# Two Mamba blocks as one stream of 32 chunks, their step sizes and weights prepared inside the MLP block

### Which function is being tuned?

```python
# layer 0, its last part
h = x_in + attn_out
h = _layer_norm(h, ln_agg_g, ln_agg_b)
mlp = jax.nn.relu(h @ W1 + b1) @ W2 + b2
x1 = _layer_norm(mlp + h, ln_out_g, ln_out_b)

# layer 1: along rows ("mh") and along columns ("mv")
def _mamba2(u, in_w, conv_w, conv_b, dt_bias, A_log, D, norm_w, out_w):
    zxbcdt = u @ in_w.T
    z, xBC, dt = ...                                  # 512, 640 and 8 columns
    xBC = silu(_dwconv_causal(xBC, conv_w, conv_b))   # 4 taps
    dt = softplus(dt + dt_bias)
    dA = exp(dt * -exp(A_log))
    # step: h = h * dA_t + (dt_t * x_t) * B_t;  y_t = C_t . h
    y = (ys + x * D) * silu(z)
    y = y * rsqrt(mean(y * y) + 1e-05) * norm_w
    return y @ out_w.T
h = concatenate([h1, h2])    # rows; v the same on the transposed grid
out = concatenate([v, h]) @ fc_w.T + fc_b
```

### What does the change do?

The MLP block transposes each chunk of its output two chunks later, multiplies it with the dt columns of both directions, and keeps raw dt in SBUF; GpSimd splits the projection weights of both directions there, and the softplus and decays of the rows' first half are made between its chunks. Its hidden banks are used in the order 2, 3, 0, 1, and its loops are unrolled. One Mamba block then takes 32 chunks, the first 16 by rows, the others by columns; a column chunk adds the rows' result, loaded again. The decays have one buffer instead of two, the scan's result is multiplied in place, and the squares are written over silu(z).

```diff
--- before.py
+++ after.py
...
+class Carried:
+    def __init__(self, nc, ctx):
+        t_ = Tools(nc, ctx, "dt")
+        n = TOK // P
+        self.win_hi = [t_.sb(f"win_hi{d}", [P, KT, DT0], F32R) for d in range(2)]
+        self.win_lo = [t_.sb(f"win_lo{d}", [P, KT, DT0], F32R) for d in range(2)]
+        self.raw = [t_.sb(f"raw{d}", [P, n, NH]) for d in range(2)]
+        self.dt = [t_.sb(f"dt{d}", [P, n, NH]) for d in range(2)]
+        self.step = {s: t_.sb("dt_" + s, [P, n, NH]) for s in ("x", "e", "u", "d", "lnu", "r")}
+        self.dtb, self.nega = [[t_.sb(f"{v}{d}", [P, NH]) for d in range(2)] for v in ("dtb", "nega")]
...
+def block_mlp(nc, x, attn_dram, W, x1, mamba, carried):
...
+            def load_win(d):
+                need(sp, win_split, 2 * KT * d)
+                sp.dma_start(win[:, :, :], mamba[d]["in_wT"][:, 0:DT0].rearrange("(k p) n -> p k n", p=P))\
+                    .then_inc(win_loaded, 16)
...
+                pool.wait_ge(win_loaded, 16 * d + 16)
+                for k in range(KT):
+                    pool.tensor_copy(carried.win_hi[d][:, k], win[:, k]).then_inc(win_split, 1)
+                pool.wait_ge(win_split, 2 * KT * d + KT)
...
+                    pool.tensor_tensor(carried.win_lo[d][:, k], win[:, k], carried.win_hi[d][:, k], ALU.subtract)\
+                        .then_inc(win_split, 1)
...
+            def turn_x1(c):
+                pe.wait_ge(o_ready, c + 1)
+                pe.wait_ge(hid_ready, FT * min(c + 2, NCHUNK))
+                need(pe, rows_copied, c)
+                need(pe, raw_copied, 2 * c)
+                for k in range(KT):
+                    for t in range(TT):
+                        mm = pe.transpose(HID_[k][:, t * P:(t + 1) * P], o[c % 2][:, t, k * P:(k + 1) * P], ident[:, :])
+                    mm.then_inc(x1_turned, 1)
+            def rows_of_dt(c):
+                if c == 0:
+                    pe.wait_ge(wdt_loaded, 32)
+                pe.wait_ge(x1T_copied, 2 * c + 2)
+                for k in range(KT):
+                    for t in range(TT):
+                        mm = pe.matmul(HID_[0][t * 32:(t + 1) * 32, 0:P], wdt[:, k, :], x1T[:, k, t * P:(t + 1) * P],
+                                       start=(k == 0), stop=(k == KT - 1))
+                mm.then_inc(rows_done, 1)
+            def turn_rows(c):
+                pe.wait_ge(rows_copied, c + 1)
+                pe.transpose(HID_[1][:, 0:P], raw_rows[:, :], ident[:, :]).then_inc(raw_done, 1)
...
+            def mlp(c, u):
                 pe.wait_ge(hT_ready, 2 * c + 2)
-                for m in range(FT):
-                    need(pe, hid_ready, FT * (c - 1) + m + 1)
+                for i, m in enumerate(ORDER):
+                    need(pe, hid_ready, FT * (c - 1) + i + 1)
+                    if c >= 2 and m == 0:
+                        pe.wait_ge(rows_copied, c - 1)
+                    if c >= 2 and m == 1:
+                        pe.wait_ge(raw_copied, 2 * (c - 1))
                     for k in range(KT):
                         mm = pe.matmul(HID_[m][:, :], w1[:, k, m * P:(m + 1) * P], hT[u][:, k, :],
                                        start=(k == 0), stop=(k == KT - 1))
                     mm.then_inc(hid_done, 1)
+                    if i == 0:
+                        rows_of_dt(c - 2)
+                    if i == 1:
+                        turn_rows(c - 2)
...
+            for c in range(NCHUNK):
+                if c + 1 < NCHUNK:
+                    times_wo(c + 1, 1 - c % 2)
+                turn_x1(c - 2)
+                mlp(c, c % 2)
+            for c in (NCHUNK - 2, NCHUNK - 1):
+                turn_x1(c)
+                rows_of_dt(c)
+                turn_rows(c)
...
+            for c in range(NCHUNK):
+                copy_x1T(c - 2)
+                relu(c, c % 2)
+                if c + 1 < NCHUNK:
+                    copy_hT(c + 1, 1 - c % 2)
                 root(1, c)
...
+                if c == 11:
+                    act.wait_ge(x_ready, 1)
+                    act.activation(step_["e"][:, 0:HN, :], step_["e"][:, 0:HN, :], ACT.Exp, scale=-1.0).then_inc(e_ready, 1)
+                if c == 13:
+                    act.wait_ge(u_ready, 1)
+                    act.activation(step_["lnu"][:, 0:HN, :], step_["u"][:, 0:HN, :], ACT.Ln).then_inc(ln_ready, 1)
...
+            act.wait_ge(prod_ready, 1)
+            act.activation(step_["u"][:, 0:HN, :], step_["u"][:, 0:HN, :], ACT.Exp)
...
+                if c == 10:
+                    dve.wait_ge(raw_copied, NCHUNK)
+                    dve.tensor_tensor(s["x"], raw[0][:, 0:HN, :], per_head(dtb[0], HN), ALU.add).then_inc(dt_chain, 1)
+                    dve.wait_ge(dt_chain, 1)
+                    dve.scalar_tensor_tensor(out=s["e"], in0=s["x"], scalar=-1.0, in1=s["x"],
+                                             op0=ALU.mult, op1=ALU.max).then_inc(x_ready, 1)
...
+            front(0, 0)
+            for c in range(NCHUNK):
+                if c + 1 < NCHUNK:
+                    front(c + 1, 1 - c % 2)
+                back(c, c % 2)
+                softplus(c)
...
+        ALL = 2 * NCHUNK
...
-        dAb = [sb(f"dAb{u}", [P, PAIR, NH * L]) for u in range(2)]
+        dAb = sb("dAb", [P, PAIR, NH * L])
         inj = sb("inj", [P, PAIR, NH, L])
-        decay = sb("decay", [P, PAIR, NH * L])
-        S = sb("S", [P, PAIR, NH, L])
-        y, sq = sb("y", [P, CT, CHUNK]), sb("sq", [P, CT, CHUNK])
+        S = sb("S", [P, PAIR, NH * L])
+        y = sb("y", [P, CT, CHUNK])
...
-                    need(sp, scanned, PAIR * (c - 1))
+                if c < ALL:
+                    need(sp, scanned, PAIR * c)
...
+            for d, w in enumerate(W2):
+                sp.dma_start(cw[d][:], w["conv_w"]).then_inc(w_loaded, 16)
+                sp.dma_start(cb[d][:], w["conv_b"]).then_inc(w_loaded, 16)
+            for d, w in enumerate(W2):
+                for dst, src in ((out_w[d], w["out_w"].rearrange("(k p) n -> p k n", p=P)),
+                                 (fcw[d], w["fc_wT"].rearrange("(k p) n -> p k n", p=P)),
+                                 (dskip[d][:, :], w["D"]), (normw[d][:, :], w["norm_w"])):
+                    sp.dma_start(dst, src).then_inc(out_w_loaded, 16)
+                if d == 0:
+                    load_x1(1)
+                    sp.dma_start(bias[:, :], w["fc_b"].partition_broadcast(P)).then_inc(out_w_loaded, 16)
+                    sp.wait_ge(first_ready, 1)
+                    store_decay(0, 0, HN)
+                    sp.wait_ge(dA_stored, 16)
+                    load_decay(0)
+            sp.dma_start(dt_dram[2].rearrange("(n p) h -> p n h", p=P), raw[1][:, :, :]).then_inc(raw_stored, 16)
+            load_x1(2)
...
+            def turn_first_decay():
+                pe.wait_ge(first_zeroed, 2)
+                for g in range(HN // 16):
+                    mm = pe.transpose(G_[:, g * P:(g + 1) * P], step_of_dt["u"][:, g * 16:(g + 1) * 16, :]
+                                      .rearrange("p n h -> p (n h)"), ident[:, :])
+                mm.then_inc(first_turned, 1)
...
-            if cols:
-                turn_x1(0)
-                pe.wait_ge(win_split, 4)
-                for i in range(NG):
-                    group(0, i)
-            else:
-                for c in range(NPRO + 2):
-                    if c < NPRO:
-                        turn_prologue(c)
-                    if c == 2:
-                        turn_x1(0)
-                        pe.wait_ge(wdt_loaded, 32)
-                    if c >= 2 and c <= NPRO + 1:
-                        if c == 2:
-                            raw_rows_of(0)
-                        if c - 1 < NPRO:
-                            raw_rows_of(c - 1)
-                        turn_rows(c - 2)
...
-            fold()
-            for k in range(-1, NCHUNK):
-                if k >= 0 and k + 1 < NCHUNK:
+            turn_first_decay()
+            turn_x1(0)
+            for i in range(NG):
+                group(0, i)
+            fold(0)
+            for k in range(-1, ALL):
+                if k >= 0 and k + 1 < ALL:
                     for i in range(NG):
                         group(k + 1, i)
                 if k >= 0:
                     y_products(k)
                 for n, (_, _, _, first) in enumerate(PARTS):
-                    if not cols and first is not None and k == first + 6:
+                    if k == first + 6:
                         pe.wait_ge(z_silued, CT * (k + 2))
                         turn_decay(n, PR_[2])
-                if k + 1 < NCHUNK:
+                if k + 1 < ALL:
                     turn_x(k + 1)
-                    if k == -1 and not cols:
-                        pe.wait_ge(dAT_ready, 1)
+                    if k == -1:
+                        pe.wait_ge(first_ready, 1)
                     products_of_b_c(k + 1)
...
-                    need(dve, s_ready, PAIR * c)
+                    dve.wait_ge(dAb_loaded, 32 * (c + 1))
```

(171 more changed lines are left out.)

488 lines of the change are left out of this document (162 added, 326 removed).

### What does the profiler show before the change?

One profiled execution on the slowest core, in us unless ns is written; L12 is line 12 of the kernel. 1 busy time (PEld: TensorE's weight loads), 2 busy tenths in 40 slices (PEclk: granted clock), 3 DMA queues, 4 the chain that ended last, 5 costly groups with the idle time before them and its releaser, 6 DMA issues. The chain is left out here.

```text
span 2679.5 us, 42034 instructions
## 1 busy us (share of the span) xinstructions
PE 2115.2 (79%) x16504; PEld 1397.5 (52%) x16504; DVE 2078.8 (78%) x2344; ACT 1196.7 (45%) x1877; POOL 969.6 (36%) x494
## 2 busy tenths in 40 slices
PE   8992664666666666664999967999999959999998
PEld 7882642111111111112676645777777747777776
DVE  3332686999999999995788855888888848888886
ACT  2222784545544445442222214555555425554553
POOL 1110216999999999994000000111112111112111
PEclk9997887999999999998999978999999979999999
DMA  5656431122122122102223244132222142333341
GB/s 196 226 204 140 97 64 20 24 38 35 22 40 35 21 41 35 20 18 83 63 79 94 71 145 96 47 90 74 65 64 68 41 130 56 104 85 80 89 102 33
DMA packets 330095, 203.11 MB, mean 76 GB/s; under 512 B 235456, under 2 KB 311744, under 8 KB 325312
## 3 DMA queue, kind: packets, MB, share of 16 engines
q1 hardware_dynamic: 321216, 167.13, 25.7%
q0 software_dynamic: 8704, 33.56, 3.2%
HBM read 132.71 MB, written 67.90 MB: 75 GB/s over the span
## 5 line engine op out<-in xcount | busy, mean ns | idle before, releaser
L551 DVE TENSOR_TENSOR tri_av<-att,tri_v2ps 128x2816 f32<-128x2816 f32 x256 | 768.9, 3080 | 54.2 <-ACT tri_v2ps L600 47.9
L551 POOL TENSOR_TENSOR tri_av<-att,tri_v2sb 128x1280 f32<-128x1280 f32 x256 | 746.7, 2928 | 58.0 <-PE tri_bank L580 30.1
L580 PE MATMUL tri_bank<-tri_av,tri_w 128*32 128x512 f32 x4096 | 507.1, 614 | 305.4 <-DVE tri_av L551 297.9
L621 ACT ACTIVATE tri_ev<-tri_bank 128x512 f32<-128x512 f32 x512 | 302.3, 597 | 419.2 <-PE tri_bank L580 379.5
L580 PEld LDWEIGHTS tri_bank<-tri_av,tri_w 128*32 128x32 f32 x4096 | 130.2, 111 | 681.7 <-ACT tri_ev L621 359.1
L1602 DVE SCALAR_TENSOR_TENSOR mv_cv<-mv_bank,mv_cw,mv_cv 128x504 f32<-128x504 f32 (+2 forms) x240 | 171.4, 730 | 63.4 <-ACT mv_cv L1344 60.7
L1602 DVE SCALAR_TENSOR_TENSOR mh_cv<-mh_bank,mh_cw,mh_cv 128x504 f32<-128x504 f32 (+2 forms) x240 | 172.1, 730 | 57.9 <-ACT mh_cv L1344 55.3
L1125 POOL TENSOR_TENSOR mh_rstd<-mh_ms,mh_neghalf 128x4 f32<-128x4 f32 x16 | 16.2, 1010 | 403.0 <-DVE mh_ms L1646 403.0
L1125 POOL TENSOR_TENSOR mv_rstd<-mv_ms,mv_neghalf 128x4 f32<-128x4 f32 x16 | 16.1, 1008 | 389.7 <-DVE mv_ms L1646 389.7
L1207 PE MATMUL mh_bank<-mh_xT_hi,mh_win_hi 128*128 128x512 f32 x288 | 122.4, 425 | 34.8 <-DVE mh_cv L1602 28.7
L1207 PE MATMUL mv_bank<-mv_xT_hi,mv_win_hi 128*128 128x512 f32 x288 | 121.5, 422 | 28.9 <-DVE mv_cv L1602 15.5
(11 more groups left out here) (219 smaller groups left out, 4134.2 us busy)
## 6 DMA issues: line engine op xcount, KB each, us to landing
qk_t<-prj_qk POOLq DMA_DIRECT2D x16, 1024.0 KB, 6.5
v<-prj_vs POOLq DMA_DIRECT2D x16, 1024.0 KB, 4.7
mixed_t<-tri_ev SPq DMA_DIRECT2D x1024, 8.0 KB
mh_dAb<-dA_rows SPq DMA_DIRECT2D x32, 512.0 KB, 8.0
mv_dAb<-dA_cols SPq DMA_DIRECT2D x32, 512.0 KB, 6.8
prj_xin<-in_x SPq DMA_DIRECT2D x16, 512.0 KB, 4.5
smx_q<-qk_t SPq DMA_DIRECT2D x8, 1024.0 KB, 10.4
smx_kb<-qk_t SPq DMA_DIRECT2D x128, 64.0 KB, 2.3
```

What stands on the lines that cost most here:

```text
L551: eng.tensor_tensor(av[m % 2][:, :, d0:d1, :], a.unsqueeze(2).broadcast_to((P, 2, d1 - d0, N)), v2.unsqueeze(1).broadcast_to((P, 2, d1 - d ...
L580: mm = pe.matmul(bank[i % NB][s * M:(s + 1) * M, :], w[i // WB % 2][:, i % WB, s, :], av[i // 2 % 2][:, i % 2, s * STRIP_D:(s + 1) * STRIP ...
L621: act.activation(ev[e % 2][:, i % EB, :], bank[i % NB][:, :], ACT.Copy).then_inc(o_copied, 1)
```

### How long did it take before?

| | |
|---|---|
| time, median of 3 runs (lowest to highest) | 2673.04 us (2668.93 to 2675.51) |
| the profiled execution: its own time, its span | 2681.8 us, 2679.5 us |
| PE, DVE, ACT, POOL busy | 2115.2, 2078.8, 1196.7, 969.6 us |
| mean granted clock of TensorE | 0.949 of full speed |
| MLP block, first instruction | at 1245.67 us |
| rows' Mamba block, first instruction | at 1578.84 us |
| columns' Mamba block, first instruction | at 2158.03 us |
| scans of one chunk with two products between (last chunk of the rows) | from 2124.90 to 2130.66 us |
| a chunk's decays, issue to landing (median) | 8.0 us (rows), 6.8 us (columns) |

### What happened to the run time?

Change in run time: -2.6%.

| | before | after |
|---|---|---|
| time, median (lowest to highest) | 2671.84 us (2668.93 to 2675.51) | 2601.95 us (2597.45 to 2606.49) |
| ratio, 95% interval | | 0.9737 (0.9723 to 0.9751) |
| span of the profiled execution | 2679.5 us | 2602.9 us |
| MLP block, first instruction to the next block's | 1245.67 to 1578.84: 333.2 us | 1247.36 to 1605.50: 358.1 us |
| from there to the end of the span | 1100.7 us | 997.4 us |

The account below looks back on a forecast made before the run. The prediction took TensorE to bound the kernel in the MLP. It set 98 us less in the Mamba part against 42 us more in the MLP: net 56 us less, 2617 us, range 2598 to 2645.

Parts of the forecast that it names:

- Its price for the added work in the MLP: In the MLP block: 33 us for work in 16 chunks plus 9 for the chain and table loads, +42 us.
- Whatever TensorE gets in the MLP is paid in full: In the MLP: TensorE, busy 98.42 of 100 us, pays all added work, 2.0 us a chunk, 33 with all 16.
- The chain behind the last LayerNorm and the table loads: At the MLP's end: the last two chunks' chain plus table loads for Exp and Ln add 9 us.
- The new block's start, 67 us to its first root: Mamba block's start: first root after 67 us, from the second block's 75.4 with 8 off for split operands now ready.
- Thirty steps of a chunk, 907 us: In the one Mamba stream: 14 steps of 30.65 us and 16 of 29.88, first root to last but one, 907 us.
- the end, 28 us: Behind the Mamba stream's last root but one: the end of the span stays as before, 28 us.
- the forecast's 1002 us for the new part: From the new Mamba block's start to the span's end: 1002 us in place of 1100.7, so 98 less.
- The single decay buffer and the scan in place cost nothing: In the Mamba block: no cost, as a chunk's load takes 7 to 8 us and has 24 us between scans.
- The way to the other side: In the Mamba block: single buffers make each of 32 chunks 2 us longer, time about 2682 us; slower had chance 0.06.

### Why was the prediction right?

The forecast was 56 us less, 2617; measured were 69.9 us less, 2601.95, inside its range of 2598 to 2645. Its account of the gain held: the prologue and the start of a second block go, one stream pays them once, and single buffers cost nothing. Its price for the added work in the MLP did not: 42 us, where 21 to 25 were measured. Part of the hit is luck: the MLP was priced 17 to 21 us too dear and the gain of the Mamba part put 5 to 10 us too high, and these two errors have opposite signs.

**Main cause.** The kernel lost two stretches in which its engines filled up. The first is the start of the rows' Mamba block: its first scan came 88.6 us after the block's start and now comes after 34.6, its first root (the step near a chunk's end that makes 1/sqrt of its mean square) after 123.9 us and now after 69.8, as raw dt, the split weights and the first decays are there. In two more traces of the old Mamba code that root came after 118.8 and 119.0 us, so about 50 us are the change's. No run put the prologue back by itself; this rests on the traces. The second is the seam: between the last root but one of the rows and the first of the columns 101.6 us passed (99.1 and 97.4 in the two more traces), and now two steady periods, 59.8. The MLP pays for it: its block took 333.2 us before, 358.1 in the trace of the changed kernel, and 354.1 in another trace of the same MLP code. Without the dt work in the MLP (raw dt zero) the kernel took 2579.3 us, so the dt work costs about 23 us. With the 32 chunks run as two streams of 16 it took 2621.0: 19 us more by the medians, 15.8 in the trace from chunk 14 to 16, are the overlap over the seam. The other 22 to 26 of the seam's 38 to 42 us are what is left by subtraction: the second block's own start with its barrier, its loads and its weight split (there the first projection waited 11.78 us for its operands, in the one stream's start 1.41). Its parts were not run one by one.

**"Whatever TensorE gets in the MLP is paid in full", 33 of the +42 us.** This step failed. The forecast took 98.42 us busy in 100 as a full engine and added 2.0 us of busy time to each of 16 chunks (32 us; it says 33). But a chunk's period rose only from 18.85 to 19.86 us, and all chunks together cost about 13. In program order ScalarE had the next chunk's square root ahead of the third of a chunk's four ReLUs, and stood there 2.99 us for VectorE's moments, so TensorE's second product came to a halt for want of hidden activations: its first 24 matmul records took 5.94 us, and 5.18 after the change. The inserted products stand ahead of that point and fill the halt. The busy share hid it: of these 0.76 us the trace shows 0.35 as idle time of TensorE; the rest lies under records whose ends the profile models. Moving the square root behind the third ReLU in the kernel before, one line, made it 13.5 us faster (2658.5), 8.0 of them in the MLP block, where the 24 records then took 5.36 us; the same edit in the changed kernel made no measurable difference (2599.6, ratio to before 0.9737 as without it). Unrolling the loops and the new order of the banks brought the MLP only 1.2 us; the kernel as a whole got 6.5 us faster by it, the other 5 us lie outside the MLP and are unexplained, and the change may hold them too. A smaller part is the busy time itself: from start to start the added work takes 1.56 us a chunk (and the first product's records 0.2 us more), where its own records sum to 1.96, as pipelined records overlap. The Trainium skill, "PSUM — Partial Sum Buffer", section "Engine vs sequencer instructions", has ScalarE's queue as strictly first in, first out. The trace agrees: the third ReLU ran only after the square root, at 1451.34 us, though by the spacing in the run with the square root moved its input was ready at about 1449.2.

**The chain behind the last LayerNorm and the table loads, 9 us of the 42.** This was about right, 8 to 9 us. The end of the block behind the last square root grew from 8.8 to 12.2 us, 3.4. The last chunk before it grew by 4.1, of which 1.0 is the ordinary added work. The other 13 periods grew by 14.2 us, and 12 times 1.01 are 12.1 of it; the 2.1 left come with ScalarE's table loads and VectorE's dt steps, which no run took apart: the period with three loads took 21.04 us, 1.2 more than 19.86, and the two with two loads each took 20.02 and 19.37. That makes 21.7 us of growth with the chunks' 13. The 3.3 us that are left of the 25.0 came in the block's first 50 us, and another trace of the same code did not have them. The table loads took 1283 ns each in the trace, which is the figure of the Trainium skill, "ScalarE activation tables: per-element evaluation and per-set limits", section "What a function is on this engine".

**The new block's start, 67 us to its first root.** It took 69.8, and 68.7 to 69.0 in three more traces. The forecast took 8 us off the start of the columns' block, which was 75.4 us in the profile before; two more traces of that code show 72.4 and 72.8, so by the root only about 4 us came off. The first scan did come earlier, 34.6 us after the block's start against 42.9, 39.8 and 40.2. Between the first scan and the root 2.7 us came back; 1.5 of them are the first two steps of the second half's dt, which VectorE does there, and the rest is open.

**Thirty steps of a chunk, 907 us, and the end, 28 us.** They took 902.1 and 25.5. The steady period is 29.88 us as before. The end is this execution's: three more traces with the new Mamba block show 27.8 to 28.1. In the profiled execution before, the step from the fourth root to the fifth took 32.69 us with TensorE granted 0.66 of its clock in 1815 to 1820 us, and 28.95 after the change, at 1.00. Two further traces of the same Mamba code, from the runs with the moved square root and with the unrolled MLP, took 1090.8 and 1087.1 us from the rows' block to the end where the profile before had 1100.7. So the forecast's 1002 us for the new part was near (997.4, 998.5 and 999.1 in three traces), but the 1100.7 from which it was taken is 10 to 14 us more than the two other traces of that code show, and the gain was 88 to 93 us in place of 98. Less the MLP's 21 to 25 that is 63 to 72, which holds the 69.9 of the medians.

**"The single decay buffer and the scan in place cost nothing".** Held: the steady period is 29.88 us before and after, a decay load lands 5.7 to 6.4 us after its issue (medians) and had 24 us, and VectorE is idle 0.0 us in total ahead of the scans. The way to the other side, 2 us more for each chunk, did not come about.

### What carries over to other kernels?

A busy share of 98% doesn't say that added work costs its full time: look at what the engine's next operand waits for, and whether the new work stands ahead of that wait. A wait in one engine's program order (here a square root for the next chunk ahead of this chunk's ReLU) can hold up another engine; here moving one line took 8.0 us off the MLP block. Blocks of the same shape that run one after the other pay a fill and a drain each; here that was 38 to 42 us at one seam, of which about 16 were the overlap and the rest, by subtraction, the second block's own start. A profile of one execution carries that execution's accidents, before and after the change alike: here 10 to 14 us in the Mamba part before and 4 us in the MLP block after, which a second trace of the same code showed.

### What did the runs show of the hardware?

The sixteen records of the dt product, each of 128x128 with 32 columns of weights at four places in turn, took 0.57 us of TensorE's time from start to start in the midst of 128x128 products, 0.036 us each. No idle time of PE was recorded on either side of them.

At the end of the last chunk the granted clock was 1.00 in 2583 to 2593 us after the change, and 0.69 in 2660 to 2670 us before; the last two roots lay 17.9 and 20.1 us apart. In the five other traces, three of them with the new Mamba block, they were 20.2 to 20.4 us apart, so this isn't the change's doing.
